# Local attention of a decoder on one core: from units of two heads to blocks of eight heads with 160 keys per query tile

## What was changed

Stage 9 is written anew on `QuadAttention`, which gets a `window`. A block `z` is half of a batch's heads; there are 8. With a window of 32 the second tile of queries takes the 160 keys from 96 to 255, and in the turned scores the first tile of keys takes the 160 queries from 0 to 159. The turned masks stand side by side in one new constant of 288 columns, and the values have a buffer for each batch. ScalarE takes raw queries and keys out of PSUM with their squares; GpSimd makes the rotation, the root, the scaling and the keys with ones; VectorE sums the squares. The temperature is applied where the transposed queries are copied.

```diff
-            ("wo", ptile(w["L3_attn_Wo"].T)), ("temp", rows(w["L3_attn_qk_temp"]))]
+            ("wo", ptile(w["L3_attn_Wo"].T)), ("aux", aux),
+            ("temp", w["L3_attn_qk_temp"].reshape(NH).repeat(HD).reshape(KD, P).T),
+            ("windowT", np.concatenate([consts_of["near"].T, consts_of["window"][:, 0:P].T[:, 0:32], consts_of["near"].T], axis=1))]
...
     def keys(self, qt):
-        return P if self.causal is not None and qt == 0 else S
+        return P if self.causal is not None and qt == 0 else P + self.window if self.window else S
+
+    def queries(self, kt):
+
+        lo = kt * P if self.causal is not None else 0
+        hi = P + self.window if self.window and kt == 0 else S
+        return lo, hi, kt * (P + self.window if self.window else S)
...
         for kt in range(T):
-            lo = kt * P if self.causal is not None else 0
-            last = self.nc.tensor.matmul(bank[:, kt * S:kt * S + S - lo], self.kone[r:r + 32, p, Q, s, kt * P:(kt + 1) * P],
-                                         self.qm[r:r + 32, z % 2, s, lo:], start=True, stop=True)
+            lo, hi, at = self.queries(kt)
+            last = self.nc.tensor.matmul(bank[:, at:at + hi - lo], self.kone[r:r + 32, p, Q, s, kt * P:(kt + 1) * P],
+                                         self.qm[r:r + 32, z % 2, s, lo:hi], start=True, stop=True)
...
 def windowed_attention(pg, n):
...
+        att = QuadAttention(pg, ctx, f"s{n}", Free(pg, n % 2, pg.where[n]["size"]), Z, 1, fills, pg.bank[0:3], pg.bank[3:5],
+                            pg.bank[5], causal=pg.c("window"), causalT=pg.w(n, "windowT"), window=WINDOW, v_buffers=B)
...
+                for b in range(B + 3):
+                    if b < B:
+                        pool.wait_ge(raw_ready.sem, b + 1)
+                        if b >= 1:
+                            pool.wait_ge(unit_ready.sem, b)
+                        nc.gpsimd.tensor_tensor(turned[:, :, :, 0:half_dim], raw[:, :, :, half_dim:HD], sin[:, :, :, 0:half_dim],
+                                                ALU.mult).then_inc(crossed.sem, 1)
+                        nc.gpsimd.tensor_tensor(turned[:, :, :, half_dim:HD], raw[:, :, :, 0:half_dim], sin[:, :, :, half_dim:HD],
+                                                ALU.mult).then_inc(crossed.sem, 1)
+                        nc.gpsimd.tensor_tensor(straight[:], raw[:], cos, ALU.mult).then_inc(straight_ready.sem, 1)
...
+                        nc.gpsimd.tensor_tensor(turned[:], turned[:], straight[:], ALU.add).then_inc(rotated.sem, 1)
+                        length.power(pool, b)
+                        length.wait(pool, b)
...
+                        nc.gpsimd.tensor_tensor(unit[:], turned[:], over(shaped(length.t[:], (T, H)), 3, HD), ALU.mult)                            .then_inc(unit_ready.sem, 1)
+                        fills.wait_taken(pool, ("kT", b))
+                        if b >= 2:
+                            pool.wait_ge(att.turned_scored.sem, 8 * (2 * (b - 2) + 2))
+                        for s in range(2):
+                            nc.gpsimd.tensor_scalar(att.kone[:, b % 2, :, s, :], att.kblk[:, b % 2, :, s, :],
+                                                    pg.w(n, "aux")[:, s:s + 1], None, ALU.add).then_inc(kone_ready.sem, 1)
...
+                pe.wait_ge(padded.sem, 3)
+                for z in range(-6, Z + 3):
+                    i, t = z // 2, z % 2
+                    set_of(z, 0, 0)
+                    if t == 0 and ok(i + 3):
+                        turn_x(i + 3)
+                    if t == 1 and ok(i - 1):
+                        project(i - 1)
+                    set_of(z, 0, 1)
+                    if 0 <= z - 1 < Z:
+                        att.value(pe, z - 1, 1)
+                    if t == 1 and ok(i + 3):
+                        tokens("q", i + 3, 0, D)
+                    set_of(z, 1, 0)
+                    if t == 1 and ok(i + 3):
+                        tokens("kv", i + 3, D, D + 2 * KV)
+                    if 0 <= z - 1 < Z:
+                        att.turn_values(pe, z - 1)
+                    if 0 <= z + 1 < Z:
+                        att.turn_maxima(pe, z + 1)
+                    set_of(z, 1, 1)
+                    if 0 <= z < Z:
+                        att.value(pe, z, 0)
+                    if t == 0 and ok(i - 1):
+                        turn_back(i - 1)
+                    if t == 1 and ok(i + 2):
+                        pe.wait_ge(unit_ready.sem, i + 3)
+                        turn("qT", i + 2, unit)
+                        pe.wait_ge(repeated.sem, i + 3)
+                        turn("kT", i + 2, krep)
```

More of the change, by code:

```diff
@@ L853, in __init__ @@
         self.qT, self.kblk, self.kone = free.take(2, KD, S), free.take(2, KD, 2, S), free.take(2, KD, 2, S)
-        self.vaug = free.take(2, T, NH, 2 * HD)
+        self.vaug = free.take(v_buffers, T, NH, 2 * HD)
         self.nmax, self.qm = sb("nmax", [2, 2, T, P]), sb("qm", [2, 2, S])
@@ L2476, in _ @@
                 start(pg, pool, n)
[L2478 to L2487, removed]
+                nc.gpsimd.memset(att.vaug[:], 0.0).then_inc(padded.sem, 1)
@@ L2491, in _ @@
                 start(pg, pe, n)
[L2492 to L2505, removed]
@@ L2507, in turn @@
-                def turn(i, fill, src):
-                    pe.wait_ge(unit_ready.sem, unit_ready.at(i, 1))
-                    acc.wait_empty(pe, i, fill)
-                    for t in range(T):
[L2511 to L2537, removed]
@@ L2538, in _, with turn_x, tokens @@
-                batches(pe, head, tail)
+                def turn_x(b):
+                    fills.wait_empty(pe, ("x", b))
+                    transpose_tokens(nc, pe, fills.bank(("x", b)), pg.x[:, b, :, :], pg.c("ident")).then_inc(fills.full.sem, 1)
+                def tokens(name, b, lo, hi):
+                    fills.wait_taken(pe, ("x", b))
+                    fills.wait_empty(pe, (name, b))
+                    for t in range(T):
+                        last = project_tokens(nc, fills.bank((name, b))[:, t * (hi - lo):(t + 1) * (hi - lo)], w[:, :, lo:hi], xT, t)
+                    last.then_inc(fills.full.sem, 1)
@@ new lines, in turn, with turn_back @@
+                def turn(name, b, src):
+                    fills.wait_empty(pe, (name, b))
+                    transpose_tokens(nc, pe, fills.bank((name, b)), src[:, :, 0:NH, :].rearrange("p t h d -> p t (h d)"),
+                                     pg.c("ident")).then_inc(fills.full.sem, 1)
+                def turn_back(b):
+                    fills.wait_taken(pe, ("values", 2 * b + 1))
+                    fills.wait_empty(pe, ("back", b))
+                    transpose_tokens(nc, pe, fills.bank(("back", b)), att.joint[:, b % 2, :, :, :].rearrange("p t h d -> p t (h d)"),
+                                     pg.c("ident")).then_inc(fills.full.sem, 1)
@@ new lines, in project, with set_of @@
+                def project(b):
+                    fills.wait_taken(pe, ("back", b))
+                    fills.wait_empty(pe, ("y", b))
+                    for t in range(T):
+                        last = project_tokens(nc, fills.bank(("y", b))[:, t * D:(t + 1) * D], wo, oT, t)
+                    last.then_inc(fills.full.sem, 1)
+                def set_of(z, half, pair):
+                    ahead, qt = z + 1 + half, 1 - half
+                    if 0 <= ahead < Z:
+                        i, p, Q = att.place(ahead)
+                        if Q == 0 and qt == 0 and pair == 0:
+                            fills.wait_taken(pe, ("qT", i))
+                            fills.wait_taken(pe, ("kT", i))
+                        for g in (2 * pair, 2 * pair + 1):
+                            att.score(pe, ahead, qt, g)
+                    if 0 <= z < Z:
+                        i, p, Q = att.place(z)
+                        if half == 0 and pair == 0:
+                            att.wait_shifted(pe, z)
+                            pe.wait_ge(kone_ready.sem, 2 * (i + 1))
+                        for g in (2 - 2 * pair, 3 - 2 * pair):
+                            att.score_turned(pe, z, half, g)
@@ L2580, in head @@
-                def head(i):
-                    for take in takes(i) + take_turned(i):
-                        take()
-                    pad(i)
-                def tail(i, more):
-                    att.scalar(act, i, [None] * 1 + take_turned(i + 1) if more else (),
-                               early=dict(zip((4, 8, 10), takes(i + 1))) if more else {})
-                    act.wait_ge(att.valued.sem, att.valued.at(i, len(units)))
-                    nc.scalar.activation(oT[:], shaped(o_bank[:], (KD, S)), ACT.Copy).then_inc(o_taken.sem, 1)
-                    if more:
-                        pad(i + 1)
@@ L2593, in _, with take_x, take_raw_queries @@
-                batches(act, head, tail)
+                def take_x(b):
+                    fills.wait_full(act, ("x", b))
```

(119 more changed lines are left out.)

142 lines of the change are left out of this document (53 added, 89 removed).

## What the kernel has to compute

```python
def _L3_attn_ref(x, Wq, Wkv, Wo, qk_temp):
    ...
    q = (x @ Wq.T).reshape(B, L, H, DH).transpose(0, 2, 1, 3)
    kv = (x @ Wkv.T).reshape(B, L, 2, HKV, DH).transpose(2, 0, 3, 1, 4)
    k, v = (kv[0], kv[1])
    positions = jnp.arange(L)
    q, k = _apply_rope(q, k, positions)
    k = jnp.repeat(k, GROUP, axis=1)
    v = jnp.repeat(v, GROUP, axis=1)
    q = q / jnp.linalg.norm(q, axis=-1, keepdims=True).clip(1e-12) * qk_temp[None]
    k = k / jnp.linalg.norm(k, axis=-1, keepdims=True).clip(1e-12)
    row = jnp.arange(L)[:, None]
    col = jnp.arange(L)[None, :]
    allowed = (row >= col) & (row - col < WINDOW)
    scores = jnp.einsum('bhqd,bhkd->bhqk', q, k)
    scores = jnp.where(allowed[None, None], scores, NEG_INF)
    attn = jax.nn.softmax(scores, axis=-1)
    out = jnp.einsum('bhqk,bhkd->bhqd', attn, v)
    out = out.transpose(0, 2, 1, 3).reshape(B, L, D_MODEL)
    return out @ Wo.T
```

## Baseline

| what | value |
|---|---|
| median of 3 runs | 2281.6 us (2261.85 to 2281.97) |
| the profiled execution's own time | 2269.09 us |
| its span in the trace | 2267.3 us |
| TensorE busy | 1775.0 us, 78% |
| VectorE busy | 1113.1 us, 49% |
| ScalarE busy | 501.1 us, 22% |
| GpSimd busy | 554.9 us, 24% |
| 1617 to 1674 us, within stage 9 | TensorE 52.35, VectorE 37.81, ScalarE 18.80, GpSimd 21.09 us busy of 57; granted clock 0.67 |
| 1310 to 1440 us, within stage 8 | TensorE 123.07, VectorE 83.11, ScalarE 54.04, GpSimd 12.66 us busy of 130; granted clock 1.00 |

### One profiled run, no edit

How to read it: one execution, slowest core, us unless ns; L and a number is a source line. 1 busy time by engine, 2 the same in 40 slices (tenths; PEclk the granted TensorE clock), 3 DMA queues, 4 the chain that set the end, 5 groups by cost and what they waited for, 6 DMA issues and landing times. The chain is left out here.

```text
span 2267.3 us, 25135 instructions
## 1 busy us (share of the span) xinstructions
PE 1775.0 (78%) x8568; PEld 1149.4 (51%) x8568; DVE 1113.1 (49%) x2482; ACT 501.1 (22%) x1168; POOL 554.9 (24%) x479
## 2 busy tenths in 40 slices
PE   3223789699975896999888699996988898889564
PEld 2112457466644464566576466443544655555443
DVE  5996834442364232566323267234666444443424
ACT  1000313120022121455213244102333101110121
POOL 4771343100022112111001110002333133333242
PEclk8665889886887898899679899996676699899677
DMA  2003033100051103000200000003000200000232
GB/s 77 10 16 109 34 120 95 64 0 0 0 226 59 33 24 145 42 1 2 87 1 0 12 1 2 1 0 158 0 0 0 92 1 1 0 0 0 57 112 86
DMA packets 41189, 94.57 MB, mean 42 GB/s; under 512 B 20208, under 2 KB 31808, under 8 KB 39296
## 3 DMA queue, kind: packets, MB, share of 16 engines
q1 hardware_dynamic: 34384, 72.97, 8.9%
q0 software_dynamic: 6704, 20.29, 2.6%
HBM read 70.87 MB, written 22.38 MB: 41 GB/s over the span
## 5 line engine op out<-in xcount | busy, mean ns | idle before, releaser
L661 POOL TENSOR_TENSOR s_probs<-s_probs,s_sums 128x512 f32<-128x512 f32 (+1 forms) x128 | 119.4, 939 | 358.3 <-DVE s_sums L680 358.2
L445 PE MATMUL bank<-weights,s_oT 128*128 128x256 f32 x416 | 109.6, 421 | 36.1 <-ACT s_oT L3591 16.1
L948 ACT ACTIVATE weights<-bank 128x512 f32<-128x512 f32 (+1 forms) x192 | 97.5, 560 | 129.7 <-PE bank L896 86.3
L3299 PE MATMUL bank<-s_xT,weights 128*96 128x256 f32 x512 | 125.1, 390 | 0.7 <-ACT s_xT L436 0.7
L3249 POOL TENSOR_TENSOR s_rotated<-s_rotated,s_crossed 96x512 f32<-96x512 f32 x64 | 80.8, 1263 | 170.1 <-DVE s_crossed L3449 170.1
L884 PE MATMUL bank<-weights 32*128 32x512 f32 (+1 forms) x384 | 114.1, 622 | 4.1 <-DVE s_nmax L967 1.9
L964 DVE TENSOR_REDUCE s_nmax<-bank 128x2 f32<-128x512 f32 x128 | 82.6, 688 | 70.4 <-PE bank L884 69.5
L896 PE MATMUL bank<-s_qm,weights 32*128 32x256 f32 (+1 forms) x768 | 114.0, 388 | 1.3 <-ACT weights L948 1.2
L445 PEld LDWEIGHTS bank<-weights,s_oT 128*128 128x128 f32 x416 | 84.6, 209 | 60.0 <-ACT s_oT L3591 18.2
L103 POOL TENSOR_TENSOR s_norm_root_t<-s_norm_root_t,const 128x2 f32<-128x2 f32 x36 | 28.8, 799 | 341.7 <-DVE s_norm_root_t L381 341.6
L3447 DVE TENSOR_TENSOR s_rotated<-bank,weights 96x512 f32<-96x512 f32 x64 | 43.9, 686 | 134.7 <-PE bank L3299 134.7
(11 more groups left out here) (339 smaller groups left out, 3840.0 us busy)
## 6 DMA issues: line engine op xcount, KB each, us to landing
weights<-in_weights_dram SPq DMA_DIRECT2D x2, 8704.0 KB, 24.1
weights<-in_weights_dram SPq DMA_DIRECT2D x1, 8350.5 KB, 23.0
weights<-in_weights_dram SPq DMA_DIRECT2D x1, 7351.5 KB, 20.5
weights<-s_slots SPq DMA_DIRECT2D x46, 129.0 KB, 3.2
s_slots<-s_zero POOLq DMA_DIRECT2D x2, 2944.0 KB, 15.9
weights<-in_weights_dram SPq DMA_DIRECT2D x1, 5046.5 KB, 15.6
weights<-in_weights_dram SPq DMA_DIRECT2D x1, 4819.0 KB, 15.1
weights<-s_choices SPq DMA_DIRECT2D x8, 512.0 KB, 5.2
```

The lines of the kernel that those rows point to most:

```text
L445: last = self.nc.tensor.matmul(y[:, t, :], xT[:, k, t * P:(t + 1) * P], w[:, k, :], start=(k == 0), stop=(k == chunks - 1))
L661: self.nc.gpsimd.tensor_tensor(p, p, over(self.sums[:, m, :], 2, self.units[u]["keys"]), ALU.mult)\
L948: self.nc.scalar.activation(self.probs[:, u % self.RING, 0:width], self.st_banks[u % len(self.st_banks)][:, 0:width], ACT.Exp).then_inc(se ...
L3299: last = nc.tensor.matmul(ring[s % 4][0:CQ, half * S:(half + 1) * S], BIG[:, s, m, half * CQ:(half + 1) * CQ], body.xT[:, m, :], start=(m ...
```

## Measured

The kernel now needs 4.7% less time.

The kernel takes 2175.25 us in the median of 3 runs (2160.53 to 2200.7) against 2281.6; the ratio of the runs is 0.9529, with a 95% interval of 0.9391 to 0.9666. The run of 2200.7 us is counted as a slow one, so the ratio leaves it out. The profiled execution took 2175.25 us and its span is 2173.5 us, 93.8 less than before. Stage 9, from the last write of x by the stage before it to its own last, took 1531.6 to 1791.7 us = 260.1 us before and takes 1525.3 to 1695.3 us = 170.1 us now: 90.0 of the 93.8 us. The rest lies in stages that the change doesn't touch.

The account below looks back on a forecast made before the run. The prediction sized new blocks by VectorE's work: 35 us preparation, 92 us for eight blocks and 15 us ending make 142 us instead of 240, 98 less, giving 2184 us, with 2150 to 2218 holding 8 times in 10.

Parts of the forecast that it names:

- The new stage: Stage 9 after the change: about 35 us preparation, 92 us blocks and 15 us ending, about 142 us instead of 240.
- divisions, transposes and copies: Work on attention probabilities in stage 9, done in turn for each unit of two heads, which the change removes; not sized separately.
- The narrower tiles: In the new stage 9, TensorE's products, 532 and 347 ns in the stage before it, were to get narrower.
- The old stage: Stage 9 before: 1539 to about 1776 us, a 14 us head, four batches of 55.7 us, about 240 us with ending.
- 32 narrow score products: TensorE's score products of 32 rows per batch in old stage 9: mean 757 ns, 81.0 us in the stage.
- preparation: Serial GpSimd work before the first block, power 6.8 us and five passes 6 us; with projections, transposes, first maxima about 35 us.
- eight blocks of 11.5 us: Eight blocks of eight heads in new stage 9, through the preceding stage's pipeline, 92 us together.
- ending: The last block's ending in the new stage 9, taken as about 15 us.
- VectorE's sum of 11.4 us: VectorE per new block: masks and maxima 8.4 us, plus an estimated 3 us for shifts, joins, lengths and norms.
- The strongest counter-case: GpSimd's preparation holds every batch without attention alongside: over 56 us a batch, kernel about 2300 us; slower by over 1%: 0.02.

## Review

### Why the prediction was right

The kernel was forecast at 2184 us, 98 us less in the stage that changes; it takes 2175.25 us, and the stage lost 90.0 us in the traces. The direction, the size and the place were right. The two medians differ by 106 us; what the stage does not explain lies in stages that the change doesn't touch, so that the total came within 9 us is partly luck.

**The main cause.** The new stage is faster because TensorE works on several narrow products at once, with no full-array transposes of probabilities in between. TensorE's busy time in the stage fell from 215.5 to 125.4 us, 90.1 us, as much as the stage lost. With 192 transposes of a constant put back between the products of the new stage, and nothing else, the stage took 262.3 us and the kernel 1.0011 (0.9986 to 1.0036) of the time before: the whole gain was gone, though no other engine had a pass more. With all scores in one of the four row groups of TensorE the stage took 226.9 us, 57 us of the 90 back; with the values in one column group as well 203.9 us, 34 back, at a higher granted clock (0.78 against 0.59). With busy time times granted clock as an estimate of TensorE's work, that is 149 us before, 83 after and 134 with one group each, so 51 of the 66 us saved are products side by side. The forecast named the transposes; that products run side by side was not in it, so it had the size of the gain without a good part of its mechanism.

**That divisions, transposes and copies go** was named as what the change removes. Of these the transposes are shown to count, by the run that puts them back. In the kernel before, with GpSimd dividing only 16 columns of each head, the stage was 7 us shorter; with one transpose a unit instead of two or four 4 us shorter; with both 15, each in one execution. That cutting some of the transposes there buys little because one still stood between any two score products is argued, not shown. The copies were not tested alone.

**The narrower tiles** were taken to make TensorE's products shorter than in the stage before it. The records were longer, 621 and 401 ns against 532 and 347, at a granted clock of 0.66 here and 1.00 there. Between two runs with the same products in one row group the records went from 646 and 408 ns at a granted clock of 0.59 to 527 and 324 at 0.78, so the clock accounts for such a difference. With all 256 keys the stage took only 7.6 us more in the trace, at a clock of 0.73; the timed runs point to some 26.

**The old stage** was put at 240 us and took 260.1: it began at 1531.6 us and not 1539, and ended at 1791.7 and not 1776. What the forecast called 32 narrow score products a batch are 32 records, of 16 products.

**The new stage** was put at 35 us of preparation, eight blocks of 11.5 us and 15 us of ending, 142 us; it took 170.1. The preparation was right: 32.5 us to the first maximum, with the power at 6.8 us and five GpSimd passes of 0.86, 0.85, 1.54, 1.53 and 1.28 us, 6.1 together against an estimated 6. Two more passes a batch, 1.57 us each, for the keys with ones were not in it. The blocks took 13.5 us each. They were sized by VectorE's sum of 11.4 us, which is not what they waited for: VectorE was busy 70.6 of the 110 us from 1556 to 1666, some 8.8 a block. Two things stood behind the longer blocks: TensorE's granted clock of 0.50 from 1550 to 1590 us, and ScalarE's copy of the keys, which waited 39.2 us in all for GpSimd with exponentials behind it. With the power replaced by a multiplication the profiled stage took 142.2 us with blocks of 11.0 us, but the median of its five executions was 0.9503 of the kernel before on the same chip, inside the interval of the unchanged new kernel (0.9391 to 0.9666), so the split between clock and preparation stays open. The ending took 29.5 us after the last maximum: the turned scores of the last block come behind its maxima and ended 16 us later, and the output and the norms took the other 14. The two stages were both set 20 to 28 us short, and that most of this cancels in the difference is luck.

**The strongest counter-case**, that the preparation on GpSimd becomes what every batch waits for, is there in small: the waits of 39.2 us. The batches still overlap with the attention, and the stage stayed far below the old one.

### What to carry to other kernels

Compare the sum of record lengths with the busy time of a group, and count groups that interleave together: two lines of scores of 46.2 and 36.0 us were 58.6 us together. At a granted clock of 0.50, four 32-row products in two row groups took 1.62 us, and two of them with full-array transposes on either side 1.33 us. When narrow products are arranged in row or column groups, keep full-array work out from between them: 192 such transposes cost this stage 92 us, though they were only 50.0 us busy themselves. And when two stages are compared by records of the same operation, compare the granted clock first: here products with fewer columns took longer, at 0.66 against 1.00.

### What the runs showed of the hardware

Removing overlap did not always cost time. Putting the value products into one column group made the stage 23 us shorter (226.9 to 203.9 us), while TensorE's granted clock rose from 0.59 to 0.78. Nor did a busy TensorE alone decide the clock. Windows of the run with 192 transposes more (us, busy us of TensorE first, granted clock third from the end):

```profile
1680.00:1700.00 20.00, 20.00 (x77) 13.43 (x76) 7.39 (x36) 2.91 (x7) 0.00 (x0) 0.50 0.00 0
...
1720.00:1740.00 20.00, 20.00 (x95) 13.09 (x88) 7.75 (x38) 3.57 (x8) 0.00 (x0) 0.50 0.00 1
```

of the run with the scores alone in one row group:

```profile
1660.00:1680.00 20.00, 20.00 (x70) 15.20 (x71) 7.71 (x37) 4.18 (x10) 0.00 (x0) 0.50 0.00 1
```

and of the run with one row and one column group:

```profile
1660.00:1680.00 20.00, 20.00 (x126) 16.49 (x125) 12.49 (x62) 6.00 (x15) 8.08 (x3) 1.00 0.00 1
```

In all four TensorE is busy for 20.00 of 20 us; the first three ran at 0.50, which is 1.2 GHz, and the last at 1.00, 2.4 GHz. What made the difference no run here tells.

The time of GpSimd's power grew with its width: 6.78 us for 128x40, 0.70 us for 128x2, against 1.28 us for a multiplication of 128x640.
